# Overflow experts' weights issued in pieces, and the first half of the routing placed in the last stage

### What is the reference?

```python
n = flat.shape[0]                                    # 1024 tokens of 256 numbers (8 rows of 128)
logits = flat @ router_w                             # 64 experts
scores = softmax(logits)
_, topk_idx = top_k(logits + router_bias, 4)
topk_scores = take_along_axis(scores, topk_idx)
topk_scores = topk_scores / topk_scores.sum(-1)      # routing weights
comb = zeros(n, 64).at[arange(n), topk_idx].set(topk_scores)
g = silu(einsum('nd,edf->nef', flat, wg))            # wg, wu: 64 x 256 x 64
u = einsum('nd,edf->nef', flat, wu)
routed = einsum('ne,nef,efd->nd', comb, g * u, wd)   # wd: 64 x 64 x 256
sg = silu(einsum('nd,sdh->nsh', flat, swg))          # two shared experts, 256 wide each
su = einsum('nd,sdh->nsh', flat, swu)
shared = einsum('nsh,shd->nd', sg * su, swd)
x = x + routed + shared                              # flat is layernorm(x)
```

### What was edited?

- The weights of a half's eight overflow tiles (16 transfers) were issued in one run, at group 1 for the first half and after group 8 (once group 10's first products were done) for the second. They are now issued two tiles per group: at groups 1 to 4 and at groups 10 to 13.
- `place` of the first half moves from the end of stage C to the start of stage D; two PSUM banks are kept across the two stages for that. The order of the shared experts' steps on PE, ACT and DVE at the start of stage D changes with it.
- `overflow_experts` compares with one tile per partition (32 partitions x 64) in place of 32 x 64 on a single partition, and runs for both halves before the groups.
- The routing weights' large product and sum are done in four parts, at groups 2 to 5, and the rest at group 6, in place of all at group 4.
- At the end, `combine` of the second half is interleaved with the shared experts' last steps, and the last output rows wait for semaphore counts that fit.

```diff
--- before.py
+++ after.py
@@ -41,7 +41,7 @@
         r.base_a = sb("d_base_a", [P, E])
         r.base_ba = sb("d_base_ba", [P, E])
         r.steps = sb("d_steps", [P, 7])
-        r.tiles_row = sb("d_tiles_row", [1, OVER_TILES])
+        r.tile_col = sb("d_tile_col", [OVER_TILES, 1])
         r.tril = sb("d_tril", [P, P], BF16)
         r.ones = sb("d_ones", [P, P], BF16)
         r.zero_row = sb("d_zero_row", [P, E])
@@ -90,7 +90,8 @@
     link(pool.tensor_copy(r.iotab[:, :], r.iota[:, :]))
     link(pool.tensor_scalar(r.base_a[:, :], r.iota[:, :], float(R), 0.0, ALU.mult, ALU.add))
     link(pool.tensor_scalar(r.base_ba[:, :], r.iota[:, :], -float(R), float(R * (E - 1)), ALU.mult, ALU.add))
-    link(pool.tensor_copy(r.tiles_row[:, :], r.iota[0:1, 0:OVER_TILES]))
+    link(pool.iota(r.iotai[:, 0:1], pattern=[[1, 1]], base=0, channel_multiplier=1))
+    link(pool.tensor_copy(r.tile_col[:, :], r.iotai[0:OVER_TILES, 0:1]))
     link(pool.tensor_scalar(r.steps[:, :], r.iota[:, 1:8], float(R), 0.0, ALU.mult, ALU.add))
     link(pool.memset(r.zero_row[:, :], 0.0))
     link(pool.memset(r.ones[:, :], 1.0))
@@ -1064,7 +1065,7 @@
         md = nc.dram_tensor("max_parts", (NB, 16, 3, P), BF16, kind="Internal").ap()
         qd = [nc.dram_tensor(f"q_parts{g}", (D, 3, hi - lo, H, T), BF16, kind="Internal").ap() for g, (lo, hi) in enumerate(GROUPS)]
 
-        PM = [stack.enter_context(nc.psum_tensor(f"c_pm{i}", [P, 512], F32)) for i in range(2)]
+        PM = shared.PM
         PE2 = [stack.enter_context(nc.psum_tensor(f"c_pe{i}", [P, 1024], F32)) for i in range(2)]
         PVZ = stack.enter_context(nc.psum_tensor("c_pvz", [P, 512], F32))
         PT = stack.enter_context(nc.psum_tensor("c_pt", [P, 512], F32))
@@ -1241,8 +1242,6 @@
                     if h == 5 and b >= 1:
                         normalise(b - 1)
                     if h == 7 and b >= 1:
-                        if b == NB:
-                            place(nc, route, dve, link, 0, PM[1], C)
                         residual(b - 1)
                     if b == 5 and h == 3:
                         normed_rows(nc, route, dve, 0, X)
@@ -1401,7 +1400,7 @@
         xgo = (C[:, 0:4, :], WGU[:, 0, 0:1024].rearrange("p (b t) -> p b t", t=T))
         yso = (C[:, 4:8, :], WGU[:, 0, 1024:2048].rearrange("p (b t) -> p b t", t=T))
 
-        PX = [stack.enter_context(nc.psum_tensor(f"d_px{i}", [P, 512], F32)) for i in range(2)]
+        PX = shared.PM
         PGU = [stack.enter_context(nc.psum_tensor(f"d_pgu{i}", [P, 512], F32)) for i in range(2)]
         PY = [stack.enter_context(nc.psum_tensor(f"d_py{i}", [P, 512], F32)) for i in range(2)]
         PHT = stack.enter_context(nc.psum_tensor("d_pht", [P, 512], F32))
@@ -1441,9 +1440,9 @@
 
         NALL = 2 * NQ
 
-        def overflow_weights(sp, hh, i, signal):
-
-            for j in range(8):
+        def overflow_weights(sp, hh, i, signal, js=range(8)):
+
+            for j in js:
                 at = i * 8 + j
                 e = sp.value_load(eidi[0:1, hh, (bass.ds(at, 1) if not isinstance(i, int) else slice(at, at + 1))], min_val=0, max_val=E - 1)
                 t, s = j // 2, j % 2
@@ -1491,19 +1490,20 @@
             for q in range(NALL):
                 if q + 3 < NALL:
                     load(q + 3)
-                if q == 1:
+                if 1 <= q <= 4:
                     sp.wait_ge(s_eid, 1)
-                    overflow_weights(sp, 0, 0, s_wo)
+                    overflow_weights(sp, 0, 0, s_wo, range(2 * q - 2, 2 * q))
+                if NQ + 1 <= q <= NQ + 4:
+                    sp.wait_ge(s_eid, 2)
+                    sp.wait_ge(s_gu, NQ + 2)
+                    overflow_weights(sp, 1, 0, s_wo, range(2 * (q - NQ) - 2, 2 * (q - NQ)))
                 if q % NQ < NQ - 1:
                     store(sp, q)
                 if q == NQ - 1:
                     load_more(0)
-                    sp.wait_ge(s_eid, 2)
-                    sp.wait_ge(s_gu, NQ + 2)
-                    overflow_weights(sp, 1, 0, s_wo)
             load_more(1)
             for b in range(NB):
-                sp.wait_ge(s_x4, b + 1)
+                sp.wait_ge(s_x4, b + 1 if b < HB else 2 * (b // 2) + 2)
                 sp.dma_start(out[b], X[:, b, :]).then_inc(s_out, 16)
             sp.wait_ge(s_out, 16 * NB)
@@ -1562,10 +1562,11 @@
                 nc.scalar.copy(XT[:, :, 4 + 2 * j:6 + 2 * j, :], bank[:, :].rearrange("p (b c t) -> p c b t", b=2, c=2)).then_inc(route.s_xt, 1)
 
             shared_silu(0)
+            shared_silu(1)
             take_xT(0)
             take_xT(1)
-            for n in range(1, NSH):
-                shared_silu(n)
+            shared_silu(2)
+            shared_silu(3)
 
             def take_xgT(q):
                 act.wait_ge(s_px, q + 1)
@@ -1616,7 +1617,7 @@
                 take_hT(q)
                 if q == NQ:
                     take_more(0)
-                if q == 3:
+                if q == 1:
                     act.wait_ge(s_lgm, 1)
                     nc.scalar.activation(lb[:, :, :], lb[:, :, :], ACT.Exp).then_inc(s_ex, 1)
             take_y(NALL - 1)
@@ -1642,37 +1643,50 @@
 
             def shared_add(m):
                 dve.wait_ge(s_sy, m + 1)
-                nc.vector.tensor_tensor(X[:, 2 * m:2 * m + 2, :], PY[m % 2][:, :].rearrange("p (b t) -> p b t", b=2), X[:, 2 * m:2 * m + 2, :], ALU.add).then_inc(s_shx, 1)
+                ins = nc.vector.tensor_tensor(X[:, 2 * m:2 * m + 2, :], PY[m % 2][:, :].rearrange("p (b t) -> p b t", b=2), X[:, 2 * m:2 * m + 2, :], ALU.add)
+                if m < 2:
+                    ins.then_inc(s_shx, 1)
+                else:
+                    ins.then_inc(s_x4, 2)
 
             def overflow_experts(hh):
 
-                ecmp = scr[0:1, :, :, :].rearrange("p b k e -> p (b k) e")
-                link(nc.vector.tensor_tensor(ecmp, route.pref[0:1, hh, :].unsqueeze(1).broadcast_to([1, OVER_TILES, E]), route.tiles_row[:, :].unsqueeze(2).broadcast_to([1, OVER_TILES, E]), ALU.is_le))
-                link(nc.vector.reduce_sum(eid[:, hh, 0:OVER_TILES], ecmp, X_AXIS))
-                link(nc.vector.tensor_scalar(eid[:, hh, 0:OVER_TILES], eid[:, hh, 0:OVER_TILES], float(E - 1), None, ALU.min))
+                ecmp, esq, esqT = route.small[0:OVER_TILES, 592:656], route.small[0:OVER_TILES, 656:688], route.small[0:OVER_TILES, 688:720]
+                nc.vector.memset(esq, 0.0)
+                link(nc.vector.tensor_scalar(ecmp, route.pref[0:OVER_TILES, hh, :], route.tile_col[:, :], None, ALU.is_le))
+                link(nc.vector.reduce_sum(esq[:, 0:1], ecmp, X_AXIS))
+                link(nc.vector.transpose(esqT, esq))
+                link(nc.vector.tensor_scalar(eid[:, hh, 0:OVER_TILES], esqT[0:1, :], float(E - 1), None, ALU.min))
                 link(nc.vector.tensor_copy(eid[:, hh, OVER_TILES:OVER_TILES + 1], route.pref[0:1, hh, E - 1:E]))
                 nc.vector.tensor_copy(eidi[:, hh, :], eid[:, hh, :]).then_inc(s_eid, 1)
                 dve.wait_ge(s_eid, hh + 1)
 
+            def part_of_weights(j):
+
+                bs = slice(2 * j, 2 * j + 2)
+                link(nc.vector.tensor_tensor(scr[:, bs, :, :], oh[:, bs, :, :], lb[:, bs, :].unsqueeze(2).broadcast_to([P, 2, K, E]), ALU.mult))
+                link(nc.vector.reduce_sum(wk[:, bs, :].rearrange("p b k -> p (b k)"), scr[:, bs, :, :].rearrange("p b k e -> p (b k) e"), X_AXIS))
+
             def weights():
 
-                link(nc.vector.tensor_tensor(scr[:, :, :, :], oh[:, :, :, :], lb[:, :, :].unsqueeze(2).broadcast_to([P, NB, K, E]), ALU.mult))
-                link(nc.vector.reduce_sum(wk[:, :, :].rearrange("p b k -> p (b k)"), scr[:, :, :, :].rearrange("p b k e -> p (b k) e"), X_AXIS))
                 link(nc.vector.reduce_sum(den, wk[:, :, :], X_AXIS))
                 link(nc.vector.reciprocal(rden, den))
-                nc.vector.tensor_tensor(wt[:, :, :], wk[:, :, :], rden[:, :].unsqueeze(2).broadcast_to([P, NB, K]), ALU.mult).then_inc(s_wt, 1)
+                nc.vector.tensor_tensor(wt[:, :, :], wk[:, :, :], rden.unsqueeze(2).broadcast_to([P, NB, K]), ALU.mult).then_inc(s_wt, 1)
                 dve.wait_ge(s_wt, 1)
 
             row_moments(nc, route, dve, link, 1, shared.stats)
+            place(nc, route, dve, link, 0, PX[1], C)
+            overflow_experts(0)
             shared_hidden(0)
             normed_rows(nc, route, dve, 1, X)
-            for n_ in range(1, NSH):
-                shared_hidden(n_)
+            shared_hidden(1)
+            shared_hidden(2)
             choose(nc, route, dve, link, 1, PR)
+            shared_hidden(3)
+            place(nc, route, dve, link, 1, PR, C)
+            overflow_experts(1)
             shared_add(0)
             shared_add(1)
-            place(nc, route, dve, link, 1, PR, C)
-            overflow_experts(0)
 
             def take_xgT(q):
                 dve.wait_ge(s_px, q + 1)
@@ -1712,9 +1726,10 @@
                     dve.wait_ge(s_shx, 2)
```

(39 more changed lines are left out.)

### Where does the old version spend its time?

One profiled execution on the slowest core, in us unless ns is written; L12 is line 12 of the kernel. 1 busy time (PEld: TensorE's weight loads), 2 busy tenths in 40 slices (PEclk: granted clock), 3 DMA queues, 4 the chain that ended last, 5 costly groups with the idle time before them and its releaser, 6 DMA issues. The chain is left out here.

```text
span 503.6 us, 6328 instructions
## 1 busy us (share of the span) xinstructions
PE 315.0 (63%) x2204; PEld 204.3 (41%) x2204; DVE 267.2 (53%) x569; ACT 132.2 (26%) x269; POOL 127.4 (25%) x168
## 2 busy tenths in 40 slices
PE   0776551796398405439988828827808980599881
PEld 0453330463276302125545514516605760476350
DVE  3265454249999395517786662583706330167116
ACT  0233211654201100116654511001422330143100
POOL 2705235132000150001121017427400027200470
PEclk9987755698688856559988979977977996599897
DMA  8102403999996018934330019792664657665531
GB/s 262 52 0 49 86 0 50 117 126 376 353 340 232 0 32 168 131 48 145 115 128 5 3 29 403 302 349 104 211 182 138 215 186 211 223 209 168 169 105 63
DMA packets 59717, 76.62 MB, mean 152 GB/s; under 512 B 5227, under 2 KB 55147, under 8 KB 57859
## 3 DMA queue, kind: packets, MB, share of 16 engines
q1 hardware_dynamic: 51619, 61.66, 41.2%
q10 hardware_dynamic: 4672, 5.08, 5.9%
q0 software_dynamic: 3392, 9.44, 5.6%
HBM read 41.37 MB, written 34.70 MB: 151 GB/s over the span
## 5 line engine op out<-in xcount | busy, mean ns | idle before, releaser
L1205 DVE TENSOR_REDUCE c_nm<-c_pm 128x2 f32<-128x512 f32 x64 | 41.0, 684 | 28.6 <-PE c_pm L1275 28.0
L1170 ACT ACTIVATE c_pT<-c_pe 128x1024 f32<-128x1024 f32 x32 | 32.8, 1024 | 40.3 <-PE c_pe L1294 40.3
L1792 PE MATMUL d_px<-ident,d_xg 128*128 128x128 f32 x144 | 21.9, 301 | 30.9 <-DMA d_xg<-expert_rows_in 30.4
L1526 POOL DMA_INDIRECT expert_rows_in<-XN,d_slots x32 | 34.4, 1075 | 24.1 <-DVE d_slots L162 14.8
L1792 PEld LDWEIGHTS d_px<-ident,d_xg 128*128 128x128 f32 x144 | 17.3, 153 | 34.4 <-DMA d_xg<-expert_rows_in 31.7
L1275 PE MATMUL c_pm<-KS,c_QS 96*128 96x256 bf16 x128 | 27.0, 325 | 6.5 <-DMA c_QS<-q_parts 4.0
L961 PE MATMUL b_po<-WGU,ident 128*128 128x256 f32 x72 | 21.7, 457 | 14.0 <-DVE WGU L884 12.6
L1681 DVE COPY d_xgT<-d_px 128x512 f32<-128x512 f32 x18 | 12.4, 690 | 33.9 <-PE d_px L1792 33.8
L1294 PE MATMUL c_pe<-c_QS,KS 99*128 99x256 bf16 x128 | 21.0, 290 | 14.6 <-DMA c_QS<-max_parts 14.6
L1800 PE MATMUL d_pgu<-d_WGU,d_xgT 128*64 128x128 f32 x384 | 25.6, 290 | 0.4 <-issue 0.4
L1687 DVE TENSOR_TENSOR d_sgs<-d_pgu,d_sgs 128x256 f32<-128x256 f32 x18 | 7.6, 424 | 31.8 <-ACT d_sgs L1580 31.7
(11 more groups left out here) (282 smaller groups left out, 689.3 us busy)
## 6 DMA issues: line engine op xcount, KB each, us to landing
expert_rows_in<-b_zeros SPq DMA_DIRECT2D x6, 2048.0 KB, 16.6
d_xg<-expert_rows_in SPq DMA_DIRECT2D x18, 512.0 KB, 5.6
expert_rows_out<-d_hs SPq DMA_DIRECT2D x16, 512.0 KB, 3.6
d_WGU<-w_gu_dram SPq DMA_DIRECT2D x3, 2048.0 KB, 11.6
expert_rows_out<-b_zeros SPq DMA_DIRECT2D x2, 2048.0 KB, 17.4
KS<-k_parts SPq DMA_DIRECT2D x6, 512.0 KB
d_WD<-w_down_turned_dram SPq DMA_DIRECT2D x3, 1024.0 KB, 13.6
c_QS<-q_parts ACTq DMA_DIRECT2D x6, 384.0 KB, 13.0
```

Source lines behind the costliest of these rows:

```text
L1170: nc.scalar.activation(pT[:, b % 2, u // 2, 4 * (u % 2):4 * (u % 2) + 4, :], PE2[u % 2][:, :].rearrange("p (h q) -> p h q", h=4), ACT.Exp, ...
L1205: nc.vector.tensor_reduce(nm[:, b % 2, h, :], PM[h % 2][:, :].rearrange("p (c l) -> p c l", c=NC), X_AXIS, ALU.max, negate=True).then_inc( ...
L1526: pool.indirect_dma_start(out=XG[hh][:, :], out_offset=bass.IndirectOffsetOnAxis(ap=slots[:, hh, i:i + 1], axis=0), in_=XN[:, HB * hh + i ...
L1792: last = nc.tensor.transpose(PX[c][:, t * P:(t + 1) * P], src[:, t, c * P:(c + 1) * P], ident[:, :])
```

### How long did it take before?

| what | value |
|---|---|
| median of 3 executions | 503.82 us |
| the profiled execution's own time | 505.32 us |
| its span | 503.6 us |
| mean granted TensorE clock | 0.807 of full speed |
| busy in the span: PE, DVE, ACT, POOL | 315.0, 267.2, 132.2, 127.4 us |
| PE busy from 353.2 to 377.6 us | 10.27 of 24.4 us, granted clock 0.86 |
| PE busy from 377.6 to 388.6 us | 8.71 of 11.0 us, granted clock 0.81 |
| PE busy from 388.6 to 411.6 us | 20.72 of 23.0 us, granted clock 0.94 |
| PE busy from 411.6 to 433.2 us | 4.26 of 21.6 us, granted clock 0.66 |
| PE busy from 433.2 to 468.5 us | 31.31 of 35.3 us, granted clock 0.92 |

### Did it help?

The kernel now needs 8.1% less time.

The changed kernel takes 463.23 us, the median of 4 executions (459.95 to 464.87), against 503.81 us before (4 executions); the ratio is 0.9195, 95% interval 0.9127 to 0.9262. The profiled execution took 464.22 us with a span of 462.6 us. First the page of the kernel after: its span, and the busy time of each engine.

What follows compares the result with a forecast made beforehand. The prediction took SyncE's order of issue to bound stage D's groups. Its gains, 13 + 12 + 20 + 4 = 49 us, gave 455 us, taken as 457 us for longer landings; range 448 to 471 us.

Steps and rivals of the forecast that it cites:

- start: Up to TensorE's first products in stage D: they begin at about 329.5 instead of 342.36 us, a gain of 13 us.
- first half: Groups with two overflow tiles issued each: slowed slightly where SyncE stood 15 us, routing weights' 4.5 us fitted into gaps; 12 us gained.
- second half: Seven groups, from group 10's first products to the last result: about 35 us instead of 54.7, a gain of 20 us.
- end: After the last gather lands: one combine, one addition and the store follow, in place of four combines; 4 us gained.
- what bounds the kernel: Stage D's groups: SyncE's order of issue, overflow weights at 2.15 us a tile ahead of group 5's load, 356.22 to 371.49 us.
- The way to the other side: Eight groups' loads: each 5.4 us landing exposed beside issue, about 6 us each, near 515 us; slower by over 1%: 0.01.

### Why the time came near the forecast, and which step was mis-sized

The main cause of the gain is that SyncE issues the overflow weights in pieces, so that the loads of rows no longer stand behind 16 transfers in a row. Put alone into the kernel before, it takes the time from 502.8 to 476.1 us; taken out of the changed kernel, it puts the time from 463.2 back to 485.6 us. The change as a whole gained 40.6 us, and 8 us of it are the new order of the steps ahead of the groups: with the old order and the first half's place put back, the time goes from 463.2 to 471.2 us. The forecast was 457 us, from 448 to 471 us, as the sum of four gains: start 13 (up to the first products of group 0), first half 12 (on to the end of group 10's products), second half 20 (on to the store of the last overflow group) and end 4 us. It was right on what bounds the kernel; the gain of the second half was the term that it had too large. For the other three the size was near, in part by luck, since a reason behind each was not the right one.

**What bounds the kernel: right.** The forecast said that SyncE's order of issue held the loads of rows: 16 transfers in a row took 15 us, and the next load stood behind them. (Its price of 2.15 us for a tile's two transfers does not follow from that: 15.27 us for eight tiles is 1.91 us.) With the 16 transfers in one run again but an eighth and a quarter of their bytes, the time was 479.0 us, against 485.6 us with all bytes and 463.2 us split. So 15.8 of the 22.4 us are there with few bytes, and belong to the issue of the transfers ahead of the load. Of the 6.6 us between the two kernels with one run, 3.7 us are shorter runs of issue (2.2 and 1.5 us) and 1.5 us TensorE's clock at one group's products (3.50 us at a granted clock of 0.55, against 1.97 us), so less than 2 us are left for the bytes. The Trainium skill, "DMA: Bandwidth & Descriptors", in the section on the anatomy of one DMA (written for transfers that GpSimd issues), says that DMA engines do not wait on semaphores: any such wait is the issuing sequencer's, before dispatch. The trace of the changed kernel agrees for SyncE: it issues nothing from 383.29 us until the store at 389.28 us, whose rows VectorE has ready at 389.20 us, and the load behind that store goes out at 389.72 us, though its buffer had been free since 376.6 us.

**The start, 13 us forecast: the size was near, the reason only in part.** The first products came 12.1 us earlier in the span, 11.0 us counted from the last step of attention. The forecast was right that stage D would start 6.6 us earlier with place of the first half moved out of the stage before (it did by 7.2 us, or 6.1 us counted from the last step of attention), and that this would hardly bring the first load forward (323.22 and 323.19 us): with place back in the stage before, the start took 40.1 us, against 39.9 us. But its reason, that the scatter waits for the same slots (the row numbers that place makes), is true of the changed kernel alone. In the kernel before, the slots were ready at 298.54 us and the scatter began at 301.63 us, behind GpSimd's first step of the last stage. The move makes the slots 2.3 us later, counted from the last step of attention, and the wait behind them 2.2 us shorter. The forecast also named the two small overflow_experts as what lets the products start, and left out the new order of the steps. With the small form and the old order the start took 48.7 us, against 50.9 us before: the small form is worth 2.2 us, and the order, in which the second half's choice and placement are done before the first rows land, the other 8.8 us. That the sum of 13 us came near is luck to that extent.

**The first half, 12 us forecast, 13.1 us measured: one reason fell.** The forecast counted 4.5 us of routing weights, moved from the path into gaps, as part of the gain. With the split issue alone, and both long VectorE steps left as they were, this stretch took 55.8 us; with them shortened too, 56.1 us. While the weights are issued in one run the short steps do save something: 65.8 us with them, against 69.2 us before. The two savings overlap, and are not to be added. The forecast also put a group with issue at 5.5 us, and the stores came 5.8 us apart (341.41 to 364.56 us, four steps); that was near.

**The second half, 20 us forecast, 11.9 us measured: the term that was mis-sized.** The forecast took the seven groups from the end of group 10's first products to TensorE's last products, 54.7 us before (about 411.6 to 466.3 us), and put them at about 35 us. It gave no working; its own prices (four groups with issue at 5.5 us, three at 4.6 us) make 35.8 us. By the same marks they took 42.9 us (386.40 to 429.26 us), 8 us more; in the stretches used here, which end a little later, they went from 56.1 to 44.2 us. Two things were missed, which SyncE's timeline of the changed kernel shows:

```profile
389.28 0.38 SPq L1456 DMA_DIRECT2D expert_rows_out<-d_hs  x1
389.72 1.91 SPq L1472 DMA_DIRECT2D d_xg<-expert_rows_in  x1
392.49 0.39 SPq L1449 DMA_DIRECT2D d_wguo<-w_gu_dram  x1
...
395.56 0.53 SPq L1456 DMA_DIRECT2D expert_rows_out<-d_hs  x1
...
401.36 0.53 SPq L1456 DMA_DIRECT2D expert_rows_out<-d_hs  x1
...
407.83 1.35 SPq L1456 DMA_DIRECT2D expert_rows_out<-d_hs  x1
...
414.21 0.53 SPq L1456 DMA_DIRECT2D expert_rows_out<-d_hs  x1
```

First, the products of group 10 ended at 386.40 us, but the weights stand behind the store of group 9, whose result comes a group later, and behind a load: they begin at 392.49 us, 6.1 us late. Second, the stores are 6.2 us apart (389.28 to 414.21 us, four steps) and not 5.5. With the second half's weights left out altogether, the stretch was 37.8 in place of 44.2 us, with the stores 5.05 us apart. So up to 6.4 us of the 8 us that were missed are there only with the issue, and the rest is there without it, with row loads that take 6.47 and 7.04 us to land beside the gathers, against 5.52 us for one ahead of them. Up to 1.6 of the 6.4 us are TensorE's clock, which was granted 0.96 in this stretch with the issue and 1.00 without. This split rests on one profile each; by the medians that kernel was only 2 us faster than the changed one (461.2 and 463.2 us), so how much the whole kernel would gain without the issue is open. That the gathers make the landings slow was not tried by itself; in the kernel before, two loads issued at 443.63 and 452.86 us, after its gathers, took 5.82 and 5.91 us.

**The end, 4 us forecast, 3.9 us measured: part of it is the clock.** As forecast, the last gather sets the end of the changed kernel, and two steps of VectorE are left behind it: in its chain of waits the gather is issued at 454.16 us and lands 2.86 us later. In the kernel before, the chain goes through the shared experts' products on TensorE instead. With the split issue alone, which leaves the end as it was, this stretch took 34.3 us, against 36.0 us. The difference lies in the first two groups of those products. The chains of waits of the kernel before, and then of the kernel with the split issue alone:

```profile
468.51 2.42 PE d_pgu L1761 x4
470.93 2.95 PE d_pht L1761 x4
```

```profile
439.35 1.96 PE d_pgu L1762 x4
441.31 1.72 PE d_pht L1762 x4
```

They took 5.4 and 3.7 us, at a granted clock of 0.83 and 1.00 over the first 10.3 us. So 1.7 of the 3.9 us are clock, and the interleaved end is worth about 2 us of its own: the size of 4 us was met partly by luck.

**The way to the other side, 515 us, did not come.** It had every load's landing exposed beside the issue, about 6 us in each of eight groups. In the chain of waits of the changed kernel only three landings of row loads stand after group 1: 5.25 us (issued at 354.14 us), 5.18 us (365.99) and 6.56 us (409.24). TensorE's longest wait for rows after the first group's was 3.41 us.

Together: 49 us were forecast and 41.0 us are between the two spans. The second half alone fell short by 8 us; the 2 us that the start fell short were made up by the first half and by 1.1 us ahead of the first mark, where the kernels do not differ. The time of 463.2 us lies 6 us above the 457 us forecast, and inside its range.

### What carries over to other kernels?

Where one engine issues all transfers in program order, as SyncE does here, a long run of small transfers should not stand in front of a load that the pipeline waits for: cut the run to what fits into one step of the pipeline, and look at which wait each piece stands behind, not only at how long it is. Where one engine is both the last to prepare the next phase and the first to take its data, do the preparation while the data is on its way; moving it across a stage's border was worth nothing here, because it came as much later as the wait behind it became shorter. Savings on two paths that run side by side are not added up: the one that is not last shows its worth only while the other is fast.

### What did the runs show of the hardware?

The time that SyncE takes to issue a small transfer depends little on its bytes: with an eighth and a quarter of them, a tile's two transfers and its expert number still took 1.62 us in place of 1.89 us. That is from one tile to the next, in a run of eight.

A scatter of 128 rows costs GpSimd 1.27 us from one to the next (302.06 to 307.13 us in the changed kernel, four steps), so the sixteen of a half take 20 us. The start of the changed kernel waits for them: the first scatter is issued at 300.61 us and the first load at 323.19 us. With place put back into the stage before, it was the same (294.73 and 318.58 us).

The comparison of one row of 2,048 elements took VectorE 2.28 us on one partition; 64 elements on each of 32 partitions took 0.21 us. The Trainium skill, "VectorE: DVE Perf Modes", in the section on the trn2 errata, gives (N + 151) / 0.96 ns for an addition of N fp32 elements per partition, which is an estimate of 2.29 and 0.22 us for these two. They are comparisons, and the second takes its other operand as one number per partition; the traces agree with the estimate all the same, and it is the length per partition that counts.
